# A gated recurrence over 64 steps: the low part of r*h from a scan, an estimated z for the state's high part, z*hh ahead of the state's scan

## The chip, the cores and the metric

The kernel runs on the 8 cores of one Trainium2 chip, each with its own 16 of the 128 sequences; the cores exchange nothing. The metric is the device time of the slowest core in microseconds (us), median of several runs. A core has TensorE (PE, matmuls; PEld is its weight loads), VectorE (DVE), ScalarE (ACT), GpSimd (POOL) and SyncE (SP, which issues the DMAs).

## The reference, cut to what matters

```
vz, vr, vh = video @ C_z + b_z, video @ C_r + b_r, video @ C + b
xz, xr, xh = seq @ W_z, seq @ W_r, seq @ W          # 64 steps, 256 -> 256
def step(h, (xzt, xrt, xht)):
    z  = sigmoid(xzt + h @ U_z + vz)
    r  = sigmoid(xrt + h @ U_r + vr)
    hh = tanh(xht + (r * h) @ U + vh)
    return (1 - z) * h + z * hh
out = x + all 64 states
```

The state h has 256 units for each of the 16 sequences of a core: 128 partitions by 2 halves by 16, that is 32 columns. Each step depends on the one before, so a core does 64 steps one after the other.

## The kernel before

**Numbers in parts.** The matmuls of the recurrence take 16-bit inputs, so a 32-bit value is split in a high part (16 bits) and a low part (what is left). `h @ U` becomes h_hi·U_hi + h_hi·U_lo + h_lo·U_hi, and `(r*h) @ U` the same with rh_hi and rh_lo. Each product is 4 matmuls (2 halves in, 2 halves out). The state is held times 4096.

**The trick of the estimates.** The high part does not have to be the exact rounding of the value: any number near it will do, if the low part is value minus that number. So the high parts are made early from estimates. From h_hi·U_hi alone comes `r_guess`, and rh_hi = r_guess * h_hi. From rh_hi·U_hi alone comes `hh_guess`, and h_hi = z * hh_guess * 4096 + (1-z) * h. Only the low parts need exact r and hh.

**One step** t (1 to 62), with the lines of the profile:

- PE: 4 matmuls for hh_guess (L386, into `hh_ps`), 8 with rh_hi for hh (L363), up to two of the projection x·W of a later chunk (L408), then, once `rh_lo` is there, 4 with rh_lo (L355), and what is left of the step's projections. Once `h_hi` is there: 4 for r_guess (L386, into `r_ps`), 8 for r and 8 for z with h_hi (L363); once the scan's row is there, 4 for r (L355) and 4 for z (L376) with h_lo.
- ACT: r (L582, into PSUM), z (L585), hh_guess (L591), `z_state` = 4096*z (L594, `factors` in the profile), hh (L605, into `terms`), r_guess (L612), and now and then a copy that seeds sums (L529, L543) or rounds x (L521).
- DVE: `rh` = h*r, `minus_s` = (z-1)*h (L700), `rh_lo` = rh - rh_hi, `q_guess` = 4096*z*hh_guess, a piece of other work (a low part of x, L718, or half an output), `h_hi` = q_guess - minus_s (`frames<-q_guess,minus_s`), `s_less_hi` = -minus_s - h_hi (`terms<-minus_s,frames`), the **scan** (L760), `q` = z_state*hh, `rh_hi` = r_guess*h_hi (`frames<-r_guess,frames`), `h_all` = q - minus_s, and the output y = h/4096 + x (L710). Those without a line are `combine`, L690.

**The scan** is one VectorE instruction over 64 elements. Its `factors` are pairs (0, z_state), its `terms` pairs (hh, s_less_hi). It goes state = factor*state + term, so every second result is z_state*hh + s_less_hi, which is h_lo. It takes the place of two dependent operations.

**Order.** Each engine runs its own list in the order of the code, and waits for semaphores on its way. Time is divided in 4 chunks of 16 steps. While a chunk's recurrence runs, its steps do the next chunk's projection, 36 matmuls of 256 columns, as `FILLERS`: in steps 1 to 15, 17 to 31 and 33 to 47, 2 or 3 each. Steps 48 to 62 have in their place one matmul of zeros (L419). Dictionaries (`SEED_STEPS`, `X_HI_STEPS`, `X_LO_PIECES`, `HALVED_BEFORE`, `BLOCK_STEPS`) tell which step does what of the other work. Step 0 and step 63 stand outside the loop.

## Time and profile before

| | |
|---|---|
| runs | 147.5, 147.07, 149.18 us; median 147.5 |
| profiled execution | 147.87 us; spans of the 8 cores 143.5 to 146.1 us |
| slowest core | core 1, span 146.1 us, mean granted TensorE clock 0.963 of full speed |
| busy on core 1 | PE 131.2 us (90%), PEld 109.3 (75%), DVE 117.9 (81%), ACT 78.3 (54%), POOL 3.6 (2%) |
| chain that ended last | PE 52%, DVE 31%, ACT 5%, DMA 5%, issue 4% |

The profiled execution is 0.4 us over the median, and 1.8 us of it lie outside core 1's span. The granted clock is at full speed from the fourth of the page's 40 slices on; before that the inputs are loaded. Busy shares say little here: matmuls overlap in the rows, so PE reads as busy 90% while it often waits. What counts is the length of one step, and which chain of waits sets it. In the timelines a merged row of four matmuls shows the first one's start.

### The profile page before, as it was taken

Reading aid. Unit: us, or ns where it says so; the run is one execution under the profiler, and the core shown is the slowest. Engines: PE = TensorE matmul, PEld = TensorE weight load, DVE = VectorE, ACT = ScalarE, POOL = GpSimd, SP = SyncE. Lnnn points to the kernel's source line nnn. Section 1 sums busy time; section 2 is a strip of 40 time slices with the busy share of each in tenths; the row PEclk is TensorE's granted clock in tenths of the full one; section 3 lists DMA queues with packets and bytes.
Section 4 is the critical chain, followed back from the end, with each engine's and each line's share of the span. In section 5 each row is a group of like instructions: output and inputs, shape, how many; then the busy total and the mean of one; then the engine's idle time right before and its main releaser. Section 6 shows DMA issues by size and latency. Waiting matters only on the chain.

```text
span 146.1 us, 7311 instructions; the slowest of 8 cores (143.5 to 146.1 us)
## 1 busy us (share of the span) xinstructions
PE 131.2 (90%) x2967; PEld 109.3 (75%) x2967; DVE 117.9 (81%) x761; ACT 78.3 (54%) x437; POOL 3.6 (2%) x9
## 2 busy tenths in 40 slices
PE   7749999999999989999999899999999888888882
PEld 2349898888888778888788778788888666677661
DVE  0544857888898999888998889888888898888883
ACT  3013935565465566665655666754556464645451
POOL 2005200000000000000000000000000000000000
PEclk9975589999999999999999999999999999999999
DMA  4898000000000020000000010000000100000000
GB/s 134 201 289 282 33 0 4 7 2 4 4 0 7 4 76 0 4 2 7 4 4 0 31 52 4 0 4 7 2 4 4 72 4 2 4 4 4 32 29 20
DMA packets 2914, 4.94 MB, mean 34 GB/s; under 512 B 704, under 2 KB 832, under 8 KB 2880
## 3 DMA queue, kind: packets, MB, share of 16 engines
q1 hardware_dynamic: 2880, 4.48, 10.2%
q8 instruction: 23, 0.38, 1.1%
q14 instruction: 11, 0.09, 0.2%
HBM read 3.43 MB, written 1.05 MB: 31 GB/s over the span
## 4 chain that ended last, share of the span: by engine, by line
PE 52%; DVE 31%; ACT 5%; DMA 5%; issue 4%; SPq 1%; DVEq 0%
PE pre L363 16%; PE pre L355 11%; PE pre L408 9%; PE r_ps L386 7%; DVE rh L690 6%; DVE frames L690 5%; ACT r_ps L582 5%; DMA c_raw<-c 5%; DVE minus_s L700 4%; DVE rh_lo L690 4%; DVE q_guess L690 3%; PE pre L419 3%; PE hh_ps L427 2%; DVE y_sb L710 2%; DVE row L760 2%
## 5 line engine op out<-in xcount | busy, mean ns | idle before, releaser
L363 PE MATMUL pre<-frames,u_hi 128*128 128x48 f16 x756 | 45.2, 183 | 0.0
L363 PE MATMUL pre<-frames,u_lo 128*128 128x48 f16 x756 | 45.1, 183 | 0.0
L363 PEld LDWEIGHTS pre<-frames,u_hi 128*128 128x128 f16 x756 | 32.4, 96 | 0.0
L363 PEld LDWEIGHTS pre<-frames,u_lo 128*128 128x128 f16 x756 | 32.4, 96 | 0.0
L605 ACT ACTIVATE terms<-pre 128x32 f32<-128x32 f32 x64 | 12.9, 202 | 24.8 <-PE pre L355 23.6
L760 DVE TENSOR_TENSOR_SCAN row<-factors,terms 128x64 f16<-128x64 f32 x62 | 18.1, 291 | 6.4
L355 PEld LDWEIGHTS pre<-rh_lo,u_hi 128*128 128x128 f16 x252 | 10.4, 96 | 14.9 <-DVE rh_lo L690 13.2
L582 ACT ACTIVATE r_ps<-pre 128x32 f32<-128x32 f32 x63 | 11.5, 182 | 18.7 <-PE pre L355 16.6
L355 PE MATMUL pre<-rh_lo,u_hi 128*128 128x16 f16 x252 | 16.3, 173 | 5.4 <-DVE rh_lo L690 5.4
L386 PE MATMUL r_ps<-frames,u_hi 128*128 128x48 f16 x248 | 16.6, 185 | 2.9 <-DVE frames L690 1.4
L612 ACT ACTIVATE r_guess<-r_ps 128x32 f32<-128x32 f32 x62 | 12.3, 198 | 10.0 <-PE r_ps L386 3.9
L386 PEld LDWEIGHTS r_ps<-frames,u_hi 128*128 128x128 f16 x248 | 10.5, 96 | 8.7 <-DVE frames L690 3.4
L355 PE MATMUL pre<-row,u_hi 128*128 128x16 f16 x252 | 16.3, 173 | 0.0
L386 PE MATMUL hh_ps<-frames,u_hi 128*128 128x48 f16 x248 | 16.0, 183 | 0.2 <-DVE frames L690 0.2
L710 DVE SCALAR_TENSOR_TENSOR y_sb<-h_all,x_sb 128x32 f32<-128x32 f32 (+2 forms) x76 | 14.0, 185 | 1.9
L376 PE MATMUL pre<-row,u_hi 128*128 128x48 f16 (+1 forms) x252 | 15.4, 179 | 0.0
L690 DVE SCALAR_TENSOR_TENSOR rh<-h_all,r_ps 128x32 f32<-128x32 f32 x63 | 11.9, 189 | 3.1 <-ACT r_ps L582 1.7
L594 ACT ACTIVATE factors<-z 128x32 f32<-128x32 f32 x62 | 14.2, 229 | 0.0
L690 DVE SCALAR_TENSOR_TENSOR terms<-minus_s,frames 128x32 f32<-128x32 f32 x62 | 12.0, 194 | 2.1
L408 PE MATMUL pre<-x_hi,w_hi 128*128 128x256 f32 x48 | 12.9, 346 | 0.0
L585 ACT ACTIVATE z<-pre 128x32 f32<-128x32 f32 x64 | 12.7, 198 | 0.4 <-PE pre L408 0.2
L419 PE MATMUL pre<-const-float32-0.0 128*128 128x512 f16 x29 | 12.0, 500 | 0.8 <-PEq L816 0.8
(65 smaller groups left out, 234.4 us busy)
## 6 DMA issues: line engine op xcount, KB each, us to landing
x_sb<-x_t SPq DMA_DIRECT2D x4, 256.0 KB, 8.9
u_raw<-u SPq DMA_DIRECT2D x3, 256.0 KB, 3.3
c_raw<-c SPq DMA_DIRECT2D x3, 256.0 KB, 6.9
w_raw<-w SPq DMA_DIRECT2D x3, 256.0 KB, 8.8
out<-y_sb SPq DMA_DIRECT2D x3, 256.0 KB, 2.0
out<-y_sb SPq DMA_DIRECT2D x1, 192.0 KB, 1.9
out<-y_sb SPq DMA_DIRECT2D x1, 48.0 KB, 1.6
small_sb<-small SPq DMA_DIRECT2D x1, 19.0 KB, 6.0
```

What stands on the lines that cost most here:

```text
L355: mm = nc.tensor.matmul(sums(t, g)[:, m], weights[:, g, k, m * P:(m + 1) * P], moving[:, k], start=False, stop=last and k == NC - 1, skip_ ...
L363: mm = nc.tensor.matmul(out_wide, weights[:, g, k, m * P:(m + 1) * P], framed[name][:, k, part], start=False, stop=False, skip_group_check ...
L376: mm = nc.tensor.matmul(bank[:, at - before:at + B + behind], u_hi[:, g, k, m * P:(m + 1) * P], h_lo_row[:, start - before:start + B + beh ...
L386: mm = nc.tensor.matmul(out_wide, u_hi[:, g, k, m * P:(m + 1) * P], framed[name][:, k, part], start=False, stop=False, skip_group_check=True)
L408: mm = nc.tensor.matmul(chunk_sums(c, g, m), weights[:, g, k, m * P:(m + 1) * P], chunk_of(moving, c)[:, :, k], start=False, stop=False, s ...
L419: return nc.tensor.matmul(bank[:], zero.to_broadcast([P, P]), zero.to_broadcast([P, 512]), start=True, stop=True)
L582: nc.scalar.activation(r, sums(t, R), ACT.Sigmoid, scale=back_r).then_inc(r_ready, 1)
L594: nc.scalar.activation(z_state, z[:], ACT.Copy, scale=STATE).then_inc(z_state_ready, 1)
L605: nc.scalar.activation(hh, sums(t, H), ACT.Tanh, scale=back_h).then_inc(hh_ready, 1)
L690: return nc.vector.scalar_tensor_tensor(out=place, in0=a, scalar=scale, in1=b, op0=ALU.mult, op1=op)
L710: return nc.vector.scalar_tensor_tensor(out=y, in0=h, scalar=scale, in1=x, op0=ALU.mult, op1=ALU.add)
L760: nc.vector.tensor_tensor_scan(scanned.rearrange("p kb two -> p (kb two)"), factors[:].rearrange("p k b two -> p (k b two)"), terms[:].rea ...
```

## The change

- **rh_lo by a scan.** `rh` is gone. r now goes to SBUF, in `rh_terms` beside `minus_rh_hi` = -rh_hi, which ScalarE makes from rh_hi. `h_all` becomes every second element of `h_wide`, whose other elements are zeros. A scan with factors (0, h) and terms (r, -rh_hi) gives h*r - rh_hi, in 16 bits, in `rh_row`.
- **An estimate of z.** ScalarE takes `z_guess` from the sums of z before the part with h_lo is added. PE does z's 8 matmuls with h_hi ahead of r's, and waits for `z_guess_ready` before it adds z's last 4. h_hi of the next step now comes from z_guess: q_guess = 4096*z_guess*hh_guess less `minus_s_guess` = (z_guess-1)*h. The exact `minus_s` is made after q_guess.
- **z*hh ahead of the scan.** `q` is issued between hh and the scan, and `h_all` right behind the scan, ahead of `rh_hi`.
- **Tables.** Projections start in steps 2, 18 and 34, so 36 matmuls fall on 14 steps; the seeding copies of ScalarE stand ahead of hh and on other steps; outputs and low parts of x are spread otherwise. GpSimd clears `h_wide` in the start.

```diff
+        h_wide = sb("h_wide", [P, T, NC, B, 2])
+        h_all = h_wide[:, :, :, :, 1]
...
+        rh_terms = sb("rh_terms", [P, NC, B, 2])
+        r, minus_rh_hi = rh_terms[:, :, :, 0], rh_terms[:, :, :, 1]
+        rh_row = sb("rh_row", [P, NC, B, 2], F16)
+        rh_lo = rh_row[:, :, :, 1]
...
-        SEED_STEPS = {-1: (H, 0), 0: (H, 1), 1: (R, 0), 3: (R, 1), 4: (Z, 0), 5: (Z, 1)}
+        SEED_STEPS = {0: (H, 0), 1: (H, 1), 3: (R, 0), 4: (R, 1), 5: (Z, 0), 7: (Z, 1)}
...
-            steps = range((c - 1) * CHUNK + 1, c * CHUNK)
+            steps = range((c - 1) * CHUNK + 2, c * CHUNK)
...
+            nc.gpsimd.memset(h_wide[:, :, :, :, 0].rearrange("p t m b -> p (t m b)"), 0.0).then_inc(frames_ready, 1)
...
                 times_u_guess(t + 1, R, "h_hi").then_inc(r_guess_summed, 1)
+                times_u_framed(t + 1, Z, u_hi, "h_hi")
+                times_u_framed(t + 1, Z, u_lo, "h_hi").then_inc(z_guess_summed, 1)
                 times_u_framed(t + 1, R, u_hi, "h_hi")
                 times_u_framed(t + 1, R, u_lo, "h_hi")
-                times_u_framed(t + 1, Z, u_hi, "h_hi")
-                times_u_framed(t + 1, Z, u_lo, "h_hi")
                 pe.wait_ge(h_lo_ready, t + 1)
                 times_u(t + 1, R, u_hi, h_lo, last=True).then_inc(r_summed, 1)
+                if t + 1 < T - 1:
+
+                    pe.wait_ge(z_guess_ready, t)
                 times_u_h_lo(t + 1, Z).then_inc(z_summed, 1)
...
+            def take_minus_rh_hi(t):
+                act.wait_ge(rh_hi_ready, t)
+                nc.scalar.activation(minus_rh_hi, rh_hi, ACT.Copy, scale=-1.0).then_inc(minus_rh_hi_ready, 1)
...
+                    if t + 1 < T - 1:
+                        act.wait_ge(z_guess_summed, t)
+                        nc.scalar.activation(z_guess[:], sums(t + 1, Z), ACT.Sigmoid,
+                                             scale=back_z).then_inc(z_guess_ready, 1)
+                    take_minus_rh_hi(t + 1)
...
-            def rh_low_and_minus_s(t):
-                h_old = h_all[:, t - 1]
-                dve.wait_ge(r_ready, t)
-                if t == 1 or t - 1 in BLOCK_STEPS:
-
-                    dve.wait_ge(h_made, h_count(t - 1))
-                combine(rh[:], h_old, r, ALU.mult).then_inc(rh_made, 1)
-                dve.wait_ge(gates_ready, z_count(t))
-                nc.vector.scalar_tensor_tensor(out=minus_s[:], in0=z[:], scalar=1.0, in1=h_old, op0=ALU.subtract,
-                                               op1=ALU.mult).then_inc(s_made, 1)
-                dve.wait_ge(rh_made, rh_count(t))
-                combine(rh_lo[:], rh[:], rh_hi[:], ALU.subtract).then_inc(rh_lo_ready, 1)
...
+            def low_of_rh(t):
+
+                if t == 1:
+                    dve.wait_ge(minus_rh_hi_ready, 1)
+                else:
+                    dve.wait_ge(r_ready, t)
+                scan(rh_row[:].rearrange("p k b two -> p (k b two)"), h_wide[:, t - 1], rh_terms[:]
+                     ).then_inc(rh_lo_ready, 1)
+
+            def kept(place, z, t):
+                return nc.vector.scalar_tensor_tensor(out=place, in0=z, scalar=1.0, in1=h_all[:, t - 1],
+                                                      op0=ALU.subtract, op1=ALU.mult)
...
-                rh_low_and_minus_s(t)
+                low_of_rh(t)
...
-                z_times(q_guess[:], hh_guess[:]).then_inc(s_made, 1)
+                z_times(q_guess[:], hh_guess[:], z[:] if t == 1 else z_guess[:]).then_inc(s_made, 1)
+                kept(minus_s[:], z[:], t)
+
+                dve.wait_ge(s_made, q_guess_count(t))
+                combine(h_hi[:], q_guess[:], minus_s_guess[:], ALU.subtract).then_inc(h_made, 1)
...
                 dve.wait_ge(hh_ready, t + 1)
+                combine(q[:], z_state, hh, ALU.mult).then_inc(h_made, 1)
                 dve.wait_ge(h_made, s_less_hi_count(t))
-                nc.vector.tensor_tensor_scan(scanned.rearrange("p kb two -> p (kb two)"),
...
-                combine(q[:], z_state, hh, ALU.mult).then_inc(h_made, 1)
-                dve.wait_ge(r_guess_ready, t)
-                combine(rh_hi[:], r_guess[:], h_hi[:], ALU.mult).then_inc(rh_made, 1)
+                scan(scanned.rearrange("p kb two -> p (kb two)"), factors[:], terms[:]).then_inc(h_lo_ready, 1)
                 dve.wait_ge(h_made, q_count(t))
                 combine(h_all[:, t], q[:], minus_s[:], ALU.subtract).then_inc(h_made, 1)
+                dve.wait_ge(r_guess_ready, t)
+                combine(rh_hi[:], r_guess[:], h_hi[:], ALU.mult).then_inc(rh_hi_ready, 1)
...
+                if t + 1 < T - 1:
+                    dve.wait_ge(z_guess_ready, t)
...
+                    kept(minus_s_guess[:], z_guess[:], t + 1).then_inc(s_made, 1)
```

On VectorE, one step of the third chunk, before (from hh's successor, the scan, to the next one):

```order
L760 SCALAR_TENSOR_TENSOR row<-factors,terms 128x64
L690 SCALAR_TENSOR_TENSOR q<-factors,terms 128x32
L690 SCALAR_TENSOR_TENSOR frames<-r_guess,frames 128x2x16
L690 SCALAR_TENSOR_TENSOR h_all<-q,minus_s 128x32
L710 SCALAR_TENSOR_TENSOR y_sb<-h_all,x_sb 128x64
L690 SCALAR_TENSOR_TENSOR rh<-h_all,r_ps 128x32
L700 SCALAR_TENSOR_TENSOR minus_s<-z,h_all 128x32
L690 SCALAR_TENSOR_TENSOR rh_lo<-rh,frames 128x32
L690 SCALAR_TENSOR_TENSOR q_guess<-z,hh_guess 128x32
L718 TENSOR_TENSOR x_lo<-x_sb,x_hi 128x32
L690 SCALAR_TENSOR_TENSOR frames<-q_guess,minus_s 128x2x16
L690 SCALAR_TENSOR_TENSOR terms<-minus_s,frames 128x32
```

The same stretch with the change, from `q` on (L707 is the scan's helper, for both scans):

```order
L701 SCALAR_TENSOR_TENSOR q<-factors,terms 128x32
L707 SCALAR_TENSOR_TENSOR row<-factors,terms 128x64
L701 SCALAR_TENSOR_TENSOR h_wide<-q,minus_s 128x32
L701 SCALAR_TENSOR_TENSOR frames<-r_guess,frames 128x2x16
L727 SCALAR_TENSOR_TENSOR y_sb<-h_wide,x_sb 128x32
L719 SCALAR_TENSOR_TENSOR minus_s_guess<-z_guess,h_wide 128x32
L707 SCALAR_TENSOR_TENSOR rh_row<-h_wide,rh_terms 128x64
L701 SCALAR_TENSOR_TENSOR q_guess<-z_guess,hh_guess 128x32
L719 SCALAR_TENSOR_TENSOR minus_s<-z,h_wide 128x32
L701 SCALAR_TENSOR_TENSOR frames<-q_guess,minus_s_guess 128x2x16
L735 TENSOR_TENSOR x_lo<-x_sb,x_hi 128x32
L701 SCALAR_TENSOR_TENSOR terms<-minus_s,frames 128x32
```

Two operations behind r have become one scan, q has moved ahead of the other scan, h_hi no longer stands behind the piece of x_lo, and the number of operations in a step is the same, 12.

On ScalarE, one step from z_state to z_state, before, with what each waits for:

```order
L594 ACTIVATE factors<-z 128x32 [waits gates_ready]
L605 ACTIVATE terms<-pre 128x32 [waits hh_summed]
L612 ACTIVATE r_guess<-r_ps 128x32 [waits r_guess_summed]
L529 COPY pre<-v 128x256 [waits gates_ready]
```

and with the change:

```order
L605 ACTIVATE factors<-z 128x32 [waits gates_ready]
L538 COPY pre<-v 128x256 [waits hh_ready]
L618 ACTIVATE terms<-pre 128x32 [waits hh_summed]
L628 ACTIVATE r_guess<-r_ps 128x32 [waits r_guess_summed]
L632 ACTIVATE z_guess<-pre 128x32 [waits z_guess_summed]
L530 ACTIVATE rh_terms<-frames 128x32 [waits rh_hi_ready]
L591 ACTIVATE rh_terms<-pre 128x32 [waits r_summed]
```

The copy has moved ahead of hh, and two operations, z_guess and -rh_hi, stand ahead of r, each with a wait of its own.

## Rows read from the trace of the kernel before

**Rows 1.** The page's part 4: the chain of waits, shares by line, core 1
```profile
PE pre L363 16%; PE pre L355 11%; PE pre L408 9%; PE r_ps L386 7%; DVE rh L690 6%; DVE frames L690 5%; ACT r_ps L582 5%; DMA c_raw<-c 5%; DVE minus_s L700 4%; DVE rh_lo L690 4%; DVE q_guess L690 3%; PE pre L419 3%; PE hh_ps L427 2%; DVE y_sb L710 2%; DVE row L760 2%
```

**Rows 2.** The scan by source: count, min/median/max ns, first and last start
```profile
L760 DVE TENSOR_TENSOR_SCAN row<-factors,terms x62: 291/291/292, 24.1 to 142.0; 128x64 f16<-128x64 f32 x62
```

**Rows 3.** Timeline, VectorE, step 33: start us, duration us, instruction
```profile
84.83 0.19 DVE L690 SCALAR_TENSOR_TENSOR rh<-h_all,r_ps 128x32 f32<-128x32 f32 x1 [0.26 <-ACT r_ps L582]
84.95 0.19 DVE L700 SCALAR_TENSOR_TENSOR minus_s<-z,h_all 128x32 f32<-128x32 f32 x1
85.06 0.19 DVE L690 SCALAR_TENSOR_TENSOR rh_lo<-rh,frames 128x32 f16<-128x32 f32 x1
85.17 0.18 DVE L690 SCALAR_TENSOR_TENSOR q_guess<-z,hh_guess 128x32 f32<-128x32 f32 x1
85.38 0.19 DVE L690 SCALAR_TENSOR_TENSOR frames<-q_guess,minus_s 128x32 f16<-128x32 f32 x1
85.61 0.20 DVE L690 SCALAR_TENSOR_TENSOR terms<-minus_s,frames 128x32 f32<-128x32 f32 x1
85.91 0.29 DVE L760 TENSOR_TENSOR_SCAN row<-factors,terms 128x64 f16<-128x64 f32 x1
86.12 0.17 DVE L690 SCALAR_TENSOR_TENSOR q<-factors,terms 128x32 f32<-128x32 f32 x1
86.20 0.18 DVE L690 SCALAR_TENSOR_TENSOR frames<-r_guess,frames 128x32 f16<-128x32 f32 x1
```

**Rows 4.** Timeline, ScalarE, the same stretch
```profile
84.62 0.18 ACT L582 ACTIVATE r_ps<-pre 128x32 f32<-128x32 f32 x1
...
84.83 0.20 ACT L591 ACTIVATE hh_guess<-hh_ps 128x32 f32<-128x32 f32 x1
...
85.60 0.20 ACT L605 ACTIVATE terms<-pre 128x32 f32<-128x32 f32 x1 [0.42 <-PE pre L355]
...
86.04 0.38 ACT L529 COPY pre<-v 128x256 f32<-128x256 f32 x1
```

**Rows 5.** Timeline, TensorE, the same stretch (x4: four matmuls, the first one's start)
```profile
84.32 0.26 PE L355 MATMUL pre<-row,u_hi 128*128 128x16 f16 x4
...
84.54 0.26 PE L386 MATMUL hh_ps<-frames,u_hi 128*128 128x48 f16 x4
...
84.84 0.50 PE L408 MATMUL pre<-x_hi,w_hi 128*128 128x256 f32 x2
85.31 0.26 PE L355 MATMUL pre<-rh_lo,u_hi 128*128 128x16 f16 x4
85.42 0.37 PE L408 MATMUL pre<-x_hi,w_hi 128*128 128x256 f32 x1
85.63 0.27 PE L386 MATMUL r_ps<-frames,u_hi 128*128 128x48 f16 x4
85.75 0.26 PE L363 MATMUL pre<-frames,u_hi 128*128 128x48 f16 x4
...
86.26 0.26 PE L355 MATMUL pre<-row,u_hi 128*128 128x16 f16 x4
```

**Rows 6.** Chain of waits in step 33: start us, us, what (q: the sequencer)
```profile
85.61 0.21 DVE terms L690
...
85.84 0.02 DVEq L759
```

**Rows 7.** Who waited for whom: us in total, times, longest us
```profile
PEld pre L355 <- DVE rh_lo L690: 13.2, 49, 0.5
...
ACT u_hi L555 <- DVE scales L654: 5.8, 1, 5.8
```

**Rows 8.** Timeline, the last step's r and its matmuls with rh_lo
```profile
142.61 0.18 ACT L582 ACTIVATE r_ps<-pre 128x32 f32<-128x32 f32 x1 [0.33 <-PE pre L355]
...
143.30 0.26 PE L355 MATMUL pre<-rh_lo,u_hi 128*128 128x16 f16 x4 [0.37 <-DVE rh_lo L690]
```

**Rows 9.** Timeline, GpSimd, the first clearing in the start
```profile
0.72 0.36 POOL L337 MEMSET frames<- 128x320 f16 x1 [0.29 <-POOLq L816]
```

More of the change, by code:

```diff
@@ L620, in _ @@
                     seed(c + 1, g, half * HALF, HALF)
-                if at == CHUNK - 1 and c + 2 < CHUNKS:
-                    g, half = SEED_STEPS[-1]
-                    seed(c + 2, g, half * HALF, HALF)
+                act.wait_ge(hh_summed, t + 1)
+                nc.scalar.activation(hh, sums(t, H), ACT.Tanh, scale=back_h).then_inc(hh_ready, 1)
+                if t == 0:
+                    seed_guess(0, H)
+                if t % GROUP == GROUP - 2 and t + GROUP < T:
+                    seed_guess(t // GROUP + 1, H)
+                if 0 < t < T - 1:
+                    act.wait_ge(r_guess_summed, t)
+                    nc.scalar.activation(r_guess[:].rearrange("p m b -> p (m b)"), guess_sums(t + 1, R), ACT.Sigmoid,
+                                         scale=back_r).then_inc(r_guess_ready, 1)
+                    if t + 1 < T - 1:
[3 more added lines that the diff above has]
+                    take_minus_rh_hi(t + 1)
         @block.vector
@@ L676, in _ @@
             dve.wait_ge(scales_ready, 3)
-            dve.wait_ge(frames_ready, 3)
+            dve.wait_ge(frames_ready, 4)
             scaled(u_hi, u_raw, OF_U, R, u_hi_ready)
@@ L721, in _ @@
             dve.wait_ge(x_hi_ready, part_count(1))
-            for start in range(CHUNK, 2 * CHUNK, GROUP):
-                low_of_x(start, GROUP)
+            for start, n in ((0, 4), (4, 4), (8, 4), (12, 2), (14, 2)):
+                low_of_x(CHUNK + start, n)
             dve.wait_ge(gates_ready, z_count(0))
@@ L751, in _ @@
                     low_of_x(*X_LO_PIECES[t])
-                dve.wait_ge(s_made, q_guess_count(t))
-                combine(h_hi[:], q_guess[:], minus_s[:], ALU.subtract).then_inc(h_made, 1)
                 dve.wait_ge(h_made, h_hi_count(t))
```

85 lines of the change are left out of this document (40 added, 45 removed).

## The prediction

> **What bounds the kernel now.** I read the page's chain first. Its shares go to PE, VectorE and ScalarE lines of the recurrence alike [rows 1]: no engine is the bound, a ring of waits is. The scan starts 62 times between 24.1 and 142.0 us [rows 2], so one step takes (142.0 - 24.1)/61 = 1.933 us, and 61 such steps are 118 of the 146.1 us. The question is what sets 1.933.
>
> Then the timeline of one step, engine by engine, to follow each hand-off. The **h_lo ring**: PE's matmuls with h_lo start at 84.32 [rows 5], r at 84.62 (+0.30) [rows 4], rh at 84.83, minus_s 84.95, rh_lo 85.06, q_guess 85.17, h_hi 85.38, s_less_hi 85.61, the scan 85.91 and its end 86.20 [rows 3], and h_lo's matmuls of the next step 86.26 [rows 5]. That is 1.94, the whole step. So VectorE's own row of seven operations behind r is the bound, and what links s_less_hi to the scan is slow: s_less_hi ends 85.81, the sequencer's wait is at 85.84 [rows 6], the scan at 85.91, 0.10 for a hand-off that takes 0.03 elsewhere (q_guess's end 85.35 to h_hi 85.38) [rows 3].
>
> A **second way** to the scan is nearly as long: rh_lo ends 85.25, its matmuls start 85.31, hh 85.60 and ends 85.80 [rows 3 to 5], the same moment as s_less_hi; with a hand-off of 0.03 it would be some 0.07 shorter.
>
> A **third** is PE's list. From h_lo's matmuls at 84.32 on PE has work without a gap until the two L408 matmuls at 84.84; each of these takes 0.21 (85.42 to 85.63) [rows 5]. So PE is free for rh_lo's matmuls at 84.84 + 0.42 = 85.26, and they started at 85.31. PE's slack is 0.05. PE waited for rh_lo in 49 of the steps, 13.2 us in all by the weight loads [rows 7], most of it in steps with fewer matmuls.
>
> **The change, part by part.** All lengths count from h_lo's matmuls, x = 0.
>
> *rh_lo by a scan.* It removes rh and rh_lo (84.83 to 85.25, 0.42 with minus_s between) and puts one scan of 0.29 there [rows 2, 3]. r goes to SBUF: ScalarE's r into PSUM took 0.18, its results for SBUF 0.20 [rows 4], so 0.02 of the gain goes back.
>
> *z*hh ahead of the scan.* q waits for hh (0.03), and the scan follows q. No row shows a scan behind an operation that is still under way. Bounds: 0.08, the distance from q to the operation behind it [rows 3], and 0.20, if the scan starts 0.03 after q's end (0.17 + 0.03). I take 0.08, since it is the same q, in the same form, and the scan itself lets q start 0.21 after its start, 0.08 before its end. The scan now has one wait instead of two; the 0.10 falls away.
>
> The **low ring** then is 0.30 (to r) + 0.20 + 0.03 + 0.29 (scan) + 0.06 (to PE) + 0.30 (to hh) + 0.20 + 0.03 + 0.08 (q to scan) + 0.29 + 0.06 = **1.84**.
>
> *PE's floor.* In a step with two projections ahead of rh_lo's matmuls, those can't start before 0.52 + 0.42 = 0.94. In the low ring they would be ready at 0.30 + 0.20 + 0.03 + 0.29 + 0.06 = 0.88. So PE takes over: 0.94 + 0.29 (a group that didn't wait, 84.54 to hh_guess at 84.83) [rows 4, 5] + 0.20 + 0.03 + 0.08 + 0.29 + 0.06 = **1.89**. With the new table each of 14 steps in three chunks has two or three, 42 steps in all. A third one stands behind rh_lo's matmuls and puts r_guess's to 0.94 + 0.10 + 0.21 = 1.25. h_hi is ready for PE about then: hh_guess starts at 0.51 [rows 4], ends 0.71, q_guess 0.74, h_hi 0.95 to 1.14, PE 1.20.
>
> *The estimate of z.* It takes z, minus_s and rh_lo off the way to h_hi, and the s_less_hi way becomes short: h_hi ends 1.14, s_less_hi is done by 1.4 even with a piece of x between, and hh ends at 0.94 + 0.29 + 0.20 = 1.43. But it adds a wait on PE, of z's last four matmuls for z_guess, and behind those stand hh_guess's. This makes a **z ring**: z's matmuls to hh_guess's 0.10, to hh_guess 0.29, 0.20, 0.03, q_guess to h_hi 0.21, h_hi 0.19, to PE 0.06, r_guess's four 0.12, z's eight to z_guess 0.10 + 0.29, z_guess 0.20, to PE 0.06 [rows 3 to 5]: 1.85, and 0.01 for the gap behind a waiting matmul (0.12 against 0.10). **1.86**, above the low ring, below PE's floor. It bounds the 19 steps of the 61 that have no projections; the matmul of zeros fits in their gap.
>
> *-rh_hi on ScalarE*, 61 times in the loop. rh_hi moves behind h_all, from 0.05 ahead of x [rows 3, 5] to about 0.03 ahead, and ends at 0.16; -rh_hi starts 0.19, and r, which it stands ahead of, is due at 0.30. From r to hh_guess, two operations on, ScalarE took 0.21 [rows 4], so 0.10 each, and r is late by 0.01 at most. In a step with projections PE's 0.06 cover it. I cost it at nothing. rh_hi's end + 0.06 = 0.22 against 0.21, when PE comes to hh_guess's matmuls: a tie too. Without that cover all that follows on PE moves with it, one for one.
>
> *The seeding copies*, now ahead of hh: ScalarE is free from about 0.75 to 1.23 in such a step, and a copy of 256 takes 0.38 [rows 4]. Nothing.
>
> *VectorE's load.* The step keeps 12 operations, with a scan more; the last one ahead of the low ring's scan is done by x + 0.3, and r ends at 0.50. Nothing.
>
> *The start and the end.* GpSimd clears 2048 elements of h_wide; 320 took 0.36 [rows 9], so at most 2.3 us, and VectorE meets that wait only behind the scales, for which ScalarE has waited 5.8 us [rows 7]. Nothing. Step 1 already waits for a z_guess: 0.1 more. In the last step r to rh_lo's matmuls took 142.61 to 143.30, 0.69 [rows 8]; now 0.20 + 0.03 + 0.29 + 0.06 = 0.58: 0.1 less.
>
> **The sum.** 42 steps x (1.933 - 1.89) = 1.8; 19 x (1.933 - 1.86) = 1.4; first and last cancel. 3.2 us less. I take 3.1, since the three ties can only lose. The profiled execution becomes 147.87 - 3.1 = 144.8; it stands 0.4 over the median of 147.5, on which this is **144.4 us**, 2.1% less. Where one step slips by 0.01, the whole slips by 0.6.
>
> **The rivals.**
>
> *A. The ties lose.* Three things come within 0.02 of each other on PE: hh_guess's matmuls against rh_hi, z's against z_guess (1.25 + 0.12 + 0.39 + 0.20 + 0.06 = 2.02 against 1.89 + 0.11 = 2.00), r against -rh_hi. If z's wait is met, the gap behind it and the 0.02 push the floor to 1.91, and the other steps to 1.90. Gain 42 x 0.02 + 19 x 0.03 = 1.4, so **146.1**. For it: in steps with three projections the numbers above already say late. Against: the next step's scan moves too, which gives the room back. Chance 0.2.
>
> *B. The scan does not overlap q* (the other side). If the scan starts only when q has ended, it starts 0.17 to 0.20 behind q, not 0.08. PE's floor becomes 1.98 to 2.01, the low ring 1.93 to 1.96. Then 42 steps lose 0.05 to 0.08 each and 19 lose 0 to 0.03: 2 to 4 us more, **149.5 to 151.5**. It decides from 0.04 of lost overlap on. For it: all 62 scans started 0.10 after the operation ahead had ended, so no row shows one that overlaps. Against: q and what follows it, in every step, and q behind the scan. Chance 0.12. The Trainium skill has a rule this way, in "VectorE: DVE Perf Modes", section "The DRAIN you can't avoid": the next operation doesn't issue until the pipeline of the one before has emptied, though one that isn't held starts earlier. By the first half this change would be slower; the rows show the second half, 0.08 behind an operation of 0.17.
>
> *C. PE is no floor.* If two of the L408 matmuls take less than 0.42 here, all steps go at 1.84 to 1.86: 61 x 0.08 = 4.9, **142.6**. For it: nothing but that the rows of PE are modelled at their ends. Against: 0.21 between starts. Chance 0.06.
>
> *D. The estimates change nothing*, because ScalarE with two more operations and two more waits a step hands r on later by as much as the scan saves (0.1): **147.5**. For it: z_guess and -rh_hi now stand ahead of r in one list. Against: ScalarE was busy 54% of the time and rests 0.4 ahead of hh. Chance 0.08.
>
> My forecast has 0.54, with 143.2 to 145.6 as its own range: the bounds of the ties to one side, and steps without projections at 1.84 and a floor of 1.88 to the other.
>
> **Range and chances.** 142.9 to 147.9 leaves out B, and half of C, and what I haven't thought of; it takes in D and A. A faster result by over 2% is one under 144.6, which is in the midst of my forecast: 0.6 of that, C, and a little of A give 0.42; I say 0.44. Slower by over 2% (over 150.4) is the upper half of B: 0.06. The rest, 0.50, is within 2%, which is about what a measurement of this kernel can tell from no change.
>
> **What the new profile would show.** If I'm right: the distance between scans of a step is 1.88 to 1.90 in steps 2 to 15, 18 to 31, 34 to 47 and 1.84 to 1.87 in the others; rh_lo's matmuls in the first kind start without a wait right behind L408's (now L410), and in the second kind wait for the scan of rh; the scan starts 0.08 after q; z's last matmuls wait for z_guess at the end of the last chunk. Rival B shows as q to scan 0.17 or more; A as a wait of PE for z_guess in steps with three projections, and hh_guess's matmuls later than 0.22; C as steps all alike; D as r starting more than 0.30 behind its matmuls, with -rh_hi ending ahead of it. The prediction would be wrong if the new order made a ring I haven't followed, above all through rh_hi, which is made last on VectorE and is wanted first on PE.

## The result, and the profile after

The changed kernel took **145.95 us** (median of 4 runs, 145.3 to 146.27), the kernel before 147.83 beside it (4 runs). The ratio is 0.9888, 95% interval [0.9852, 0.9924]. A second measurement, later and beside 17 runs of the kernel before, gave 145.49 us and 0.9877 [0.9849, 0.9905]. The change gains 1.9 us by the medians (1.7 by the ratio), where I had forecast 3.1, and it stays within 2% of the kernel before. The profiled execution took 145.3 us. Its page, from the top, the row of the granted clock and the chain of part 4:

```profile
span 143.5 us, 7356 instructions; the slowest of 8 cores (140.4 to 143.5 us)
PE 131.6 (92%) x2967; PEld 112.6 (78%) x2967; DVE 116.7 (81%) x748; ACT 101.7 (71%) x561; POOL 5.8 (4%) x10
...
PEclk9965589999999999999999968999999999999997
...
DVE 63%; ACT 15%; PE 13%; DMA 4%; issue 3%; SPq 1%
DVE rh_row L707 13%; DVE frames L701 11%; ACT rh_terms L530 10%; DVE row L707 8%; DVE q_guess L701 7%; DVE q L701 7%; DVE terms L701 6%; PE pre L410 5%; ACT rh_terms L591 4%; DVE minus_s L719 4%; DMA c_raw<-c 4%; DVE h_wide L701 3%; PE hh_ps L429 2%; DVE x_lo L735 2%; PE pre L365 1%
```

Beside [rows 1] the chain has moved from PE (52%) to VectorE and ScalarE. And in the clock's row slices 24 and 25 show a 6 and an 8, where the page of before has only nines.

The length that I compare from here on is **the loop**: from the start of hh in step 0 to that of hh in step 63 (the first and the last `terms<-pre` of ScalarE), on each core. It leaves out the start, in which cores differ by up to 3 us in both kernels. Before it is 122.96 to 123.16 us on the eight cores, median 123.13. After it is 120.74 to 120.84 on seven of them, and 121.63 on core 1, the slowest. So an undisturbed core gains **2.3 us**, and core 1 has 0.8 on top. I had forecast 3.2 for this stretch.

From hh of one step to hh of the next (medians of the eight cores; I name the stretch by the step in which it begins), there are three kinds of step. Most take 1.87 to 1.89, whether they hold projections or not. Every fourth (2, 6, 10 and so on) takes 1.95. The stretches that end in steps 16 and 17 or 32 and 33, which have neither projections nor zeros, take 1.85 to 1.86, and so do those into steps 48 and 49; the stretches from 17 and from 33 take 1.92. Before, all of them take 1.93 to 1.94, the mean of [rows 2].

**One step, hand-off by hand-off.** The timeline of VectorE, core 1, in step 43 (start us, duration us, instruction), to set beside [rows 3]. It follows a fourth step, so its r is late; the ring that I read from it is as long as in the others:

```profile
101.93 0.19 DVE L701 SCALAR_TENSOR_TENSOR frames<-r_guess,frames 128x32 f16<-128x32 f32 x1
...
102.50 0.29 DVE L707 TENSOR_TENSOR_SCAN rh_row<-h_wide,rh_terms 128x64 f16<-128x64 f32 x1 [0.18 <-ACT rh_terms L591]
102.79 0.19 DVE L701 SCALAR_TENSOR_TENSOR q_guess<-z_guess,hh_guess 128x32 f32<-128x32 f32 x1
...
103.02 0.19 DVE L701 SCALAR_TENSOR_TENSOR frames<-q_guess,minus_s_guess 128x32 f16<-128x32 f32 x1
...
103.24 0.19 DVE L701 SCALAR_TENSOR_TENSOR terms<-minus_s,frames 128x32 f32<-128x32 f32 x1
103.42 0.19 DVE L701 SCALAR_TENSOR_TENSOR q<-factors,terms 128x32 f32<-128x32 f32 x1
103.53 0.28 DVE L707 TENSOR_TENSOR_SCAN row<-factors,terms 128x64 f16<-128x64 f32 x1
```

ScalarE in the same step, to set beside [rows 4]:

```profile
101.90 0.20 ACT L632 ACTIVATE z_guess<-pre 128x32 f32<-128x32 f32 x1
102.16 0.23 ACT L530 ACTIVATE rh_terms<-frames 128x32 f32<-128x32 f16 x1
102.29 0.18 ACT L591 ACTIVATE rh_terms<-pre 128x32 f32<-128x32 f32 x1
...
102.56 0.20 ACT L602 ACTIVATE hh_guess<-hh_ps 128x32 f32<-128x32 f32 x1
...
103.19 0.20 ACT L618 ACTIVATE terms<-pre 128x32 f32<-128x32 f32 x1 [0.28 <-PE pre L357]
...
103.78 0.20 ACT L632 ACTIVATE z_guess<-pre 128x32 f32<-128x32 f32 x1
```

And TensorE, to set beside [rows 5]:

```profile
101.92 0.26 PE L357 MATMUL pre<-row,u_hi 128*128 128x16 f16 x4
...
102.16 0.26 PE L378 MATMUL pre<-row,u_hi 128*128 128x48 f16 x4
...
102.27 0.26 PE L388 MATMUL hh_ps<-frames,u_hi 128*128 128x48 f16 x4
...
102.57 0.49 PE L410 MATMUL pre<-x_lo,w_hi 128*128 128x256 f32 x2
...
102.89 0.26 PE L357 MATMUL pre<-rh_row,u_hi 128*128 128x16 f16 x4
...
103.27 0.27 PE L388 MATMUL r_ps<-frames,u_hi 128*128 128x48 f16 x4
...
103.87 0.26 PE L357 MATMUL pre<-row,u_hi 128*128 128x16 f16 x4
...
104.03 0.26 PE L378 MATMUL pre<-row,u_hi 128*128 128x48 f16 x4
```

The z ring is there to be read: z_guess ends at 102.10, z's last matmuls 102.16, hh_guess's 102.27, hh_guess 102.56, q_guess 102.79, h_hi 103.02 to 103.21, r_guess's matmuls 103.27, z_guess 103.78 to 103.98, z's last matmuls 104.03. That is 1.87. The two L410 matmuls and the group with rh_lo behind them start 0.32 to 0.33 apart in all (102.57, 102.89), where I had counted 0.42. q to the scan is 0.11, where I had 0.08.

**The fourth step.** h_hi on VectorE and the group that waits for it on PE, in step 42, core 1, then the wait's own row by source (a semaphore instruction of PE's sequencer; count, min/median/max ns):

```profile
101.07 0.19 DVE L701 SCALAR_TENSOR_TENSOR frames<-q_guess,minus_s_guess 128x32 f16<-128x32 f32 x1
...
101.41 0.21 PE L388 MATMUL r_ps<-frames,u_hi 128*128 128x48 f16 x2
L501 PEldq EVENT_SEMAPHORE  x17: 51/51/51, 22.7 to 139.2; - x17
```

h_hi ends at 101.26 and the matmuls start at 101.41: 0.15. In step 43, above, it is 103.21 to 103.27: 0.06. L501 is the wait for h_hi. It is an instruction by itself 17 times, in step 1 and in each fourth step, where r_guess's matmuls wait for two semaphores: first in the code the seeding of r's bank (long done), then h_hi (the late one). In the other steps this wait stands alone, and there is no such row.

The kernel before has the same two waits in the same order, in the same 17 steps (its line is L499):

```profile
L499 PEldq EVENT_SEMAPHORE  x17: 51/51/51, 23.8 to 141.7; - x17
```

There too these matmuls start 0.15 behind h_hi's end, against 0.06 in the other steps, and yet its fourth steps take 1.93 like the rest. So the delay is not new. The change put h_hi's way to PE on the ring that sets the step, and only then did the delay cost time.

**The clock.** Busy time of each engine and the granted clock (the column behind POOL) in two stretches of core 1, then one of core 0 at the same time:

```profile
80.00:83.60 3.60, 3.03 (x88) 2.57 (x85) 3.25 (x24) 3.16 (x18) 0.00 (x0) 0.99 0.20 75
83.60:87.00 3.40, 3.40 (x70) 3.21 (x67) 2.52 (x17) 2.25 (x13) 0.00 (x0) 0.50 0.02 5
```
```profile
83.60:87.00 3.40, 3.29 (x87) 2.91 (x83) 2.97 (x21) 3.01 (x17) 0.00 (x0) 1.00 0.01 2
```

Core 1 fell from 2.4 to 1.2 GHz for 3.4 us, right behind the two steps without projections. The stretches from steps 33 and 34 took 2.55 and 2.21 in place of 1.92 and 1.95, which is 0.9 us. Core 0 went through the same steps at the full clock. In the profile of before no core falls in the middle; its slowest core:

```profile
PEclk9975589999999999999999999999999999999999
```

Its clock is at half in the start too, and at full speed from the seventh slice on (not from the fourth).

### The profile page after: what moved, and what is told of

It is laid out like the page before. It is cut to its first block, busy times and chain, and to the rows that moved or that the text cites. A ratio compares the mean times of both kernels' runs of the same rounds, so it can differ in the third digit from the quotient of the medians.

```text
span 143.5 us, 7356 instructions; the slowest of 8 cores (140.4 to 143.5 us)
## 1 busy us (share of the span) xinstructions
PE 131.6 (92%) x2967; PEld 112.6 (78%) x2967; DVE 116.7 (81%) x748; ACT 101.7 (71%) x561; POOL 5.8 (4%) x10
## 4 chain that ended last, share of the span: by engine, by line
DVE 63%; ACT 15%; PE 13%; DMA 4%; issue 3%; SPq 1%
DVE rh_row L707 13%; DVE frames L701 11%; ACT rh_terms L530 10%; DVE row L707 8%; DVE q_guess L701 7%; DVE q L701 7%; DVE terms L701 6%; PE pre L410 5%; ACT rh_terms L591 4%; DVE minus_s L719 4%; DMA c_raw<-c 4%; DVE h_wide L701 3%; PE hh_ps L429 2%; DVE x_lo L735 2%; PE pre L365 1%
## 5 line engine op out<-in xcount | busy, mean ns | idle before, releaser
L365 PE MATMUL pre<-frames,u_lo 128*128 128x48 f16 x756 | 45.6, 184 | 0.0
L707 DVE TENSOR_TENSOR_SCAN rh_row<-h_wide,rh_terms 128x64 f16<-128x64 f32 x63 | 18.4, 292 | 11.5 <-ACT rh_terms L591 10.4
L357 PE MATMUL pre<-rh_row,u_hi 128*128 128x16 f16 x252 | 16.3, 173 | 3.0 <-DVE rh_row L707 0.6
L707 DVE TENSOR_TENSOR_SCAN row<-factors,terms 128x64 f16<-128x64 f32 x62 | 17.6, 283 | 0.0
L530 ACT ACTIVATE rh_terms<-frames 128x32 f32<-128x32 f16 x63 | 14.6, 232 | 3.8 <-DVE frames L701 0.3
L378 PE MATMUL pre<-row,u_hi 128*128 128x48 f16 (+1 forms) x252 | 16.3, 183 | 0.0
L357 PEld LDWEIGHTS pre<-rh_row,u_hi 128*128 128x128 f16 x252 | 10.5, 97 | 7.3 <-DVE rh_row L707 5.2
L410 PE MATMUL pre<-x_hi,w_hi 128*128 128x256 f32 x48 | 13.4, 360 | 0.0
L591 ACT ACTIVATE rh_terms<-pre 128x32 f32<-128x32 f32 x63 | 12.1, 192 | 1.6 <-PE pre L357 1.5
L410 PE MATMUL pre<-x_hi,w_lo 128*128 128x256 f32 x48 | 12.6, 331 | 0.0
```

The costliest lines, as they stand in the source:

```text
L357: mm = nc.tensor.matmul(sums(t, g)[:, m], weights[:, g, k, m * P:(m + 1) * P], moving[:, k], start=False, stop=last and k == NC - 1, skip_ ...
L365: mm = nc.tensor.matmul(out_wide, weights[:, g, k, m * P:(m + 1) * P], framed[name][:, k, part], start=False, stop=False, skip_group_check ...
L378: mm = nc.tensor.matmul(bank[:, at - before:at + B + behind], u_hi[:, g, k, m * P:(m + 1) * P], h_lo_row[:, start - before:start + B + beh ...
L410: mm = nc.tensor.matmul(chunk_sums(c, g, m), weights[:, g, k, m * P:(m + 1) * P], chunk_of(moving, c)[:, :, k], start=False, stop=False, s ...
L530: nc.scalar.activation(minus_rh_hi, rh_hi, ACT.Copy, scale=-1.0).then_inc(minus_rh_hi_ready, 1)
L591: nc.scalar.activation(r, sums(t, R), ACT.Sigmoid, scale=back_r).then_inc(r_ready, 1)
```

## The experiments

The theories that they stand for: (1) the pair of waits costs what the fourth steps lose, because the late wait stands second; (2) it is not the waits but ScalarE's seeding copies in those steps; (3) the steps without work on PE let the clock fall; (4) the z ring binds, and where q stands brings nothing. Each ratio is to runs of the kernel before made beside that kernel (medians 147.4 to 147.8). "Loop" in the table is the median of 8 cores, in the profiled execution; the steps are its medians from step 3 on, without the stretches from 17 and 33.

| run | us | ratio, 95% interval | loop, us | fourth steps, us | others, us |
|---|---|---|---|---|---|
| before | 147.83 | 1 | 123.13 | 1.93 | 1.93 |
| after | 145.95 | 0.989 [0.985, 0.992] | 120.81 | 1.94-1.96 | 1.85-1.89 |
| swap | 144.74 | 0.980 [0.972, 0.988] | 120.43 | 1.87-1.88 | 1.85-1.88 |
| seedlate | 146.64 | 0.996 [0.992, 0.999] | 122.08 | 2.03-2.04, from 50 on 1.95 | 1.85-1.88, from 51 on some 1.97 |
| fill | 145.66 | 0.987 [0.979, 0.994] | 120.79 | 1.95 | 1.85-1.88 |
| swapfill | 144.18 | 0.977 [0.971, 0.983] | 119.50 | 1.87-1.88 | 1.86-1.89 |
| noz | 143.89 | 0.976 [0.972, 0.980] | 119.47 | 1.87-1.88 | 1.87-1.88, step 3 1.93 |
| nors | 151.53 | 1.030 [1.024, 1.036] | 126.48 | 1.99 | 1.99 |
| scanonly | 147.10 | 0.999 [0.995, 1.002] | 122.77 | 1.95, once 2.26 | 1.91, once 2.05 |
| scanfirst | 144.20 | 0.980 [0.974, 0.986] | 119.51 | 1.87-1.88 | 1.86-1.88 |
| zlate | 146.16 | 0.990 [0.985, 0.994] | 121.75 | 1.93-1.98 | 1.90-1.94, from 47 on 1.85-1.86 |
| zlate_scanfirst | 143.12 | 0.970 [0.967, 0.974] | 118.78 | 1.93-1.98 | 1.82-1.87 |
| early_r | 141.82 | 0.962 [0.960, 0.964] | 117.22 | 1.82-1.88 | 1.82-1.87 |

**swap: the late wait first.**

```diff
+                pe.wait_ge(h_made, h_hi_count(t))
                 if t == 1 or t % GROUP == GROUP - 2:
                     pe.wait_ge(guess_seeded[R], ...)
-                pe.wait_ge(h_made, h_hi_count(t))
```

> The changed kernel with one edit: ahead of r_guess's matmuls in steps 2, 6, 10, ... PE waits for h_hi first in the code and for the seeded sums second, instead of the other way round. Theory 1 (the long steps come from the pair of waits): in the changed kernel every fourth step takes 1.95 instead of 1.88, and there r_guess's matmuls start 0.146 behind h_hi's end instead of 0.057, with a wait of the sequencer between that is for h_hi. If the wait that stands second becomes the sequencer's and the first rides on the weight load, the swap makes the late one the cheap one: 15 steps of 1.95 become 1.88, the span of a core with no clock fall shrinks by 1.1 us, the time by about 1 us, ratio to before 0.981. Theory 2 (the copy of hh's sums, which now stands ahead of r_guess on ScalarE, makes them long): every fourth step stays at 1.95 and the time is that of the changed kernel, ratio 0.989.

The fourth steps came to 1.88, and these matmuls now start 0.06 behind h_hi's end in every step at the full clock. On the cores without a fall of the clock the loop is 119.47 to 119.60, **1.3 us less** than after's. Four groups of r_guess on PE, core 1, one step apart, now evenly:

```profile
98.43 0.27 PE L388 MATMUL r_ps<-frames,u_hi 128*128 128x48 f16 x4
...
100.31 0.27 PE L388 MATMUL r_ps<-frames,u_hi 128*128 128x48 f16 x4
...
102.18 0.27 PE L388 MATMUL r_ps<-frames,u_hi 128*128 128x48 f16 x4
...
104.06 0.27 PE L388 MATMUL r_ps<-frames,u_hi 128*128 128x48 f16 x4
```

Two lines in another order, and nothing else, are worth 1.3 us: some 0.075 in each of the 15 fourth steps from 6 on, and 0.12 in steps 1 and 2. That ScalarE's copies stand where they stood already speaks against theory 2. But in this profile five of the eight cores had a fall of the clock in the middle, and their loops are 120.4 to 122.0, so only part of the gain arrived in the time.

**seedlate: ScalarE's copy for h behind r_guess.**

```diff
-                if t % GROUP == GROUP - 2 and t + GROUP < T:
-                    seed_guess(t // GROUP + 1, H)
...
                                          scale=back_r).then_inc(r_guess_ready, 1)
+                    if t % GROUP == GROUP - 2 and t + GROUP < T:
+                        seed_guess(t // GROUP + 1, H)
```

> The changed kernel with one edit: ScalarE's copy of hh's sums (steps 2, 6, 10, ...) stands behind r_guess, as in the kernel before, instead of between hh and r_guess. Theory 2 (this copy makes every fourth step long): 1.95 becomes 1.88 in 15 steps, 1 us less. Theory 1 (the pair of waits on PE): r_guess can't start earlier, since its matmuls don't, and z_guess comes 0.1 later, because the copy now stands ahead of it: the steps of 1.95 become 2.0 or more, and the time rises by 0.5 to 1.5 us.

The fourth steps became longer, 2.03 to 2.04, up to step 46. From step 50 on they stay at 1.95, and some of the steps behind them take 1.97. The copy was in nobody's way where it stood, and is where it stands now. Theory 2 falls.

**fill: one matmul of zeros of 512 columns in steps 16, 17, 32, 33; swapfill: that and swap.**

```diff
+                if t in (16, 17, 32, 33):
+                    nc.tensor.matmul(pre[t // CHUNK % 2][R][:]..., zero.to_broadcast([P, P]),
+                                     zero.to_broadcast([P, 512]), start=False, stop=False, ...)
```

> The changed kernel with one matmul of zeros of 512 columns more in each of steps 16, 17, 32 and 33, behind rh_lo's matmuls, where there are no projections (the zeros are added to sums of r, which they leave as they are). Theory 3 (the slowest core is slow because PE's granted clock falls to half in the middle of the recurrence, right behind the two steps without projections): the fall at 83.6 to 87.0 us is gone on all cores, no core has a mean clock near 0.946, and the slowest core is 0.5 to 1 us faster; the steps themselves stay at 1.88, since PE is idle at that place. Rival: the fall comes from elsewhere (it is on one or two of eight cores, and on different ones): it is seen again in some core, and the time is that of the changed kernel.

> Both edits, the swapped waits and the four matmuls of zeros. By theories 1 and 3: all steps 1.87 to 1.89, no fall of the clock in the middle, and 2 us less than the changed kernel, ratio to before 0.975. By the rivals alone 0.989. If only one of the two holds, 0.982.

With fill no core's clock fell in the middle, and all eight loops are 120.65 to 120.97. With swapfill seven loops are 119.46 to 119.51, 3.6 us under before's. The eighth, core 4, fell to half from 22.7 to 29.6 us, at the loop's beginning, where this edit does nothing, and took 122.0. So the zeros took the falls away behind steps 17 and 33: there were 1 and 1 such cores in the two profiles of the changed kernel and 5 in swap, and none in fill and swapfill. The mean clocks of all executions say the same. A core with a fall on top of that of the start has 0.935 to 0.950, the others 0.956 and above (this does not tell where it fell); of the first kind are 9 of 64 cores in the changed kernel and 10 of 32 in swap, and none of 32 in fill. But the other half of theory 3, that the empty steps bring the fall, is not shown: seedlate has the same empty steps, and there it is 1 core of 80, and none in its profile. What else it takes, no run tells. A fall at the beginning is a thing of its own. The time of fill against after (0.987 against 0.989) is within the intervals, so no gain in time is shown for it.

noz, nors, scanfirst and zlate go out from swapfill, which has the pair of waits mended and no falls in the middle. scanonly goes out from the kernel before.

**noz: the estimate of z undone.** q_guess and h_hi take z and minus_s as before; z_guess, its wait on PE and minus_s_guess are gone.

```diff
-                if t + 1 < T - 1:
-                    pe.wait_ge(z_guess_ready, t)
                 times_u_h_lo(t + 1, Z).then_inc(z_summed, 1)
...
-                combine(h_hi[:], q_guess[:], minus_s_guess[:], ALU.subtract).then_inc(h_made, 1)
+                combine(h_hi[:], q_guess[:], minus_s[:], ALU.subtract).then_inc(h_made, 1)
```

> The estimate of z undone alone: h_hi comes from the exact z (minus_s first, then q_guess, h_hi), no z_guess on ScalarE, no wait of PE for it; the scan for rh_lo and z*hh ahead of the state's scan stay. The z ring is gone. h_hi comes later: r's scan at 0.53, minus_s 0.74, q_guess 0.84, h_hi 1.06 to 1.26, s_less_hi, behind the piece of x or y, to 1.48, q and the scan behind it. Theory: 1.90 to 1.92 a step, 2 us more than with the estimate, ratio 0.99. Rival (the estimate brings nothing, since its ring is as long as what it replaces): 1.87 to 1.88, ratio 0.977.

The rival held: the loop is 119.47 against 119.50, and the estimate of z brings nothing here. The ring that takes the z ring's place, over rh_hi, -rh_hi, r, the scan of rh, minus_s, q_guess and h_hi, is as long as that one: in noz's trace r starts 0.33 behind h_lo's matmuls, held by -rh_hi, and q_guess 0.11 behind hh_guess's end, behind the scan and minus_s.

**nors: the scan for rh_lo undone.**

```diff
-                scan(rh_row[:]..., h_wide[:, t - 1], rh_terms[:]).then_inc(rh_lo_ready, 1)
+                combine(rh[:], h_all[:, t - 1], r, ALU.mult).then_inc(rh_made, 1)
+                dve.wait_ge(rh_made, t)
+                combine(rh_lo, rh[:], rh_hi[:], ALU.subtract).then_inc(rh_lo_ready, 1)
```

> The kernel with the waits swapped and the clock filled, with one part undone: rh_lo is made by two operations (rh = h*r, then rh - rh_hi) as before, and ScalarE makes no -rh_hi. Theory 'the scan carries the gain': the way r, rh, minus_s or nothing, rh_lo costs 0.21 + 0.19 = 0.40 in place of 0.29, so rh_lo's matmuls come 0.10 later, at 0.97 to 1.00 behind h_lo's in place of 0.89, and with them hh and the next scan: steps of 1.92 to 1.98, ratio 0.995 to 1.01. Rival 'other parts carry it': without -rh_hi r starts earlier by up to 0.04 and q_guess with it, and steps stay at 1.87 to 1.90, ratio 0.975 to 0.985.

7.0 us more in the loop, 1.99 a step: past the end of what I expected. VectorE, core 6:

```profile
96.10 0.19 DVE L703 SCALAR_TENSOR_TENSOR rh<-h_wide,rh_terms 128x32 f32<-128x32 f32 x1 [0.17 <-ACT rh_terms L596]
96.33 0.20 DVE L703 SCALAR_TENSOR_TENSOR rh_row<-rh,frames 128x32 f16<-128x32 f32 x1
```

Two dependent operations take 0.43 (96.10 to 96.53), the scan 0.29. Without the scan the rest of the new order is 3.3 us slower in the loop than the kernel before (126.48 against 123.13). I put that down to q ahead of the scan and r by way of SBUF, which lengthen the low ring; no run takes them apart. In this order, then, the scan carries the whole gain and pays for these.

**scanonly: the kernel before, with the scan for rh_lo and -rh_hi on ScalarE alone.** The edit is the first part of the change's diff.

> The kernel before with one part alone: rh_lo by the scan, with -rh_hi from ScalarE and r in SBUF; no estimate of z, q behind the scan, the tables of before. Theory 'the way over minus_s, q_guess, h_hi, s_less_hi is as long as the one over rh_lo': minus_s now stands behind the scan, q_guess starts at 0.85 behind h_lo's matmuls as before, and the steps stay at 1.91 to 1.93, ratio 0.99 to 1.00. Rival 'the scan alone is the whole gain': the way over hh binds and steps come to 1.87 to 1.89, ratio 0.975 to 0.985.

The step is 1.91, as expected: q_guess then still waits for minus_s behind the scan. Every fourth is 1.95, and there are two long ones, 2.05 and 2.26. In the longer of them, the same step 46 on all eight cores, VectorE stood still for 0.4 us ahead of the state's scan with nothing in the trace that it waited for; its cause stays open. In an ordinary step the scan of the state still starts 0.10 behind s_less_hi's end (1.46 to 1.56 behind h_lo's matmuls in step 38), on a pair of waits as in [rows 6]. So the scan for rh_lo by itself is no gain that can be measured (0.999). In swapfill undoing the same scan costs 7.0 us. So something else of the change has to stand beside the scan. Of the parts, the estimate of z (noz) and q ahead of the scan (scanfirst) can each be taken away without loss; no run takes away both and leaves the rest, so which of them lets the scan's gain through stays open.

**scanfirst, zlate, and both.** If two rings are tied, shortening one brings nothing as long as the other stands, and something once the other is open. The low ring is shortened by putting the scan ahead of q again (scanfirst). The z ring is shortened by moving z's last matmuls, with their wait, behind hh_guess's, and z behind hh_guess on ScalarE (zlate).

```diff
-                combine(q[:], z_state, hh, ALU.mult).then_inc(h_made, 1)
                 dve.wait_ge(h_made, s_less_hi_count(t))
                 scan(scanned..., factors[:], terms[:]).then_inc(h_lo_ready, 1)
+                combine(q[:], z_state, hh, ALU.mult).then_inc(h_made, 1)
```
```diff
                 times_u_guess(t, H, "rh_hi").then_inc(hh_guess_summed, 1)
+                if t > 1:
+                    pe.wait_ge(z_guess_ready, t - 1)
+                    times_u_h_lo(t, Z).then_inc(z_summed, 1)
```

> All four of this call start from the kernel with both edits (swapped waits, four matmuls of zeros), whose steps take 1.872 to 1.88 and whose ratio to before was 0.977. This one undoes one part of the change: the scan stands ahead of z*hh again, with rh_hi behind that and h_all last, the order of the kernel before. Theory 4 (the z ring sets the step: z's last matmuls wait for z_guess, hh_guess's stand behind them, h_hi and z_guess follow from those, 0.10 + 0.295 + 0.20 + 0.03 + 0.23 + 0.19 + 0.06 + 0.51 + 0.20 + 0.06 = 1.875): the low ring gets up to 0.09 shorter, but the z ring isn't touched, so the step stays 1.875 and the time too, ratio 0.977. Rival (the low ring, 1.86 with the scan 0.11 behind z*hh, sets it, as it is only 0.01 to 0.02 shorter): the steps fall to 1.80, 4 us less, 0.95.

> One edit of another kind: z's last four matmuls (and the wait for z_guess) stand behind hh_guess's, and ScalarE takes hh_guess ahead of z. That opens the z ring: hh_guess's matmuls wait for rh_hi alone. But it puts z's four between hh_guess's and the rest, 0.1 of PE's list more between h_lo's matmuls and rh_lo's. Theory 4 with the low ring and PE's list right behind it: rh_lo's matmuls start at 0.945 instead of 0.891, and with z*hh ahead of the scan the step is 0.945 + 0.28 + 0.20 + 0.03 + 0.11 + 0.285 + 0.06 = 1.91: 1.90 to 1.91 in all steps with projections, 1.5 us more than 0.977, so 0.985 to 0.99. Rival (the z ring is all there is): steps fall to 1.86 or less.

> Both: z's last matmuls behind hh_guess's, and the scan ahead of z*hh. By theory 4 neither helps alone and the two together do: 0.945 + 0.28 + 0.20 + 0.03 + 0.29 + 0.06 = 1.81 a step, 3.7 us less than the kernel they start from, ratio 0.952. By the rivals the gain is that of one of them: 0.95 if the low ring alone counted (then scanfirst has it too), 0.97 if the z ring alone did.

Scan first alone: 119.51 against 119.50. zlate alone: 121.75, since the low ring got four more matmuls ahead of rh_lo's. Both: **118.78**, 0.7 under swapfill, with most steps at 1.82 to 1.86. So the same edit, scan first, brings nothing from swapfill and 3.0 us from zlate: with the z ring closed the low ring's length does not matter, with it open it does. I had expected 1.81 for all steps and 3.7 us; a good part is missing because every fourth was 1.93 to 1.98. The rows of PE's group and of ScalarE's copy that it needs, core 0, step of that kind and the next:

```profile
98.42 0.27 ACT L556 COPY r_ps<-pre 128x128 f32<-128x128 f32 x1
98.43 0.19 DVE L707 SCALAR_TENSOR_TENSOR frames<-q_guess,minus_s_guess 128x32 f16<-128x32 f32 x1
...
98.84 0.26 PE L388 MATMUL r_ps<-frames,u_hi 128*128 128x48 f16 x4
...
100.37 0.19 DVE L707 SCALAR_TENSOR_TENSOR frames<-q_guess,minus_s_guess 128x32 f16<-128x32 f32 x1
...
100.62 0.27 PE L388 MATMUL r_ps<-frames,u_hi 128*128 128x48 f16 x4
```

From h_hi's start to the matmuls it is 0.41 in the first, 0.25 in the second. The copy ends at 98.69, after h_hi (98.62), so it has become the late one of the pair, and it stands second. From its end to the matmuls it is 0.15 again.

**early_r: that copy ahead of z_state.**

```diff
-                if 0 < t < T - 1:
-                    act.wait_ge(gates_ready, z_count(t))
-                    nc.scalar.activation(z_state, z[:], ACT.Copy, scale=STATE)...
...
                     seed_guess(t // GROUP + 1, R)
+                if 0 < t < T - 1:
+                    act.wait_ge(gates_ready, z_count(t))
+                    nc.scalar.activation(z_state, z[:], ACT.Copy, scale=STATE)...
```

> The fastest so far (z's last matmuls behind hh_guess's, and the scan ahead of z*hh; 143.12 us, ratio 0.970) with one edit: in each fourth step ScalarE's seeding copy for r's estimate stands ahead of z_state, not behind it. Theory: in those steps r's first matmuls wait for that copy (1.35 in place of 1.25), and the step takes 1.93 to 1.98; with the copy earlier it takes 1.83 to 1.86 like the others, 15 x 0.10 = 1.5 us less: ratio 0.958 to 0.962. Rival: the copy, 0.38 long, then holds up z_state or hh, and those steps stay at 1.93 or more, ratio 0.970 or above.

The loop is 117.17 to 117.27 on all eight cores, 1.56 less. At **141.82 us, ratio 0.962 [0.960, 0.964]**, it is faster than both kernels: 5.6 us under the kernel before, almost three times the change's own gain. The chain of its page by engine:

```profile
PE 61%; DVE 26%; DMA 5%; ACT 3%; issue 2%; SPq 1%; DVEq 0%
```

PE has most of the chain again, and projections show in the steps once more: those without take 1.82, those with them up to 1.88.

**after2** is the changed kernel again, beside these.

> The changed kernel again, as the measure for the three beside it. Expected 145 to 146.3 us, ratio to the kernel before 0.985 to 0.992; steps of 1.87 to 1.88 us with every fourth at 1.95, and on one or two cores a fall of the granted clock somewhere between steps 32 and 35.

Loops of 120.63 to 120.82 on seven cores. Core 4 fell to half the clock at 83.5 us, in the same two steps (2.62 and 2.20), and was the slowest, with a span of 143.7.

## Why the prediction was wrong

The sum said 3.2 us in the loop; it is 2.3 on undisturbed cores. Step by step:

- **PE's floor, 42 steps at 1.89: wrong, to my disadvantage and by the wrong reading of a row.** I took 0.21 for each L408 matmul, from 85.42 to 85.63 [rows 5]. But at 85.63 PE started r_guess's matmuls, which wait for h_hi, and h_hi ended at 85.57 [rows 3]; the 0.21 was that wait. Two of them and what follows start 0.32 to 0.33 apart in all (102.57 to 102.89), not 0.42. PE comes to them 0.05 later than I had it, at 0.57 in an ordinary step, since z's last matmuls wait for z_guess, and is free at 0.57 + 0.33 = 0.90, not at 0.94. That takes 0.04 off the 1.89, and PE's list binds no more than the rings do.
- **The z ring, 1.86: right in its mechanism, 0.01 short.** 1.87 in the rows above, hand-off by hand-off, and it holds for all ordinary steps, not only for the 19 without projections. With all 61 steps at 1.87 the change would have gained 61 x (1.933 - 1.87) = 3.8 us.
- **Not in the sum: the pair of waits, 1.3 us.** This is the step that failed, and the largest. The z ring has 0.06 from h_hi to PE in every step. In each fourth one it is 0.15, as long as the late wait stands second; swap gives the 1.3 back. It was there to be found before: L499, the row above, stood in the kernel before, and [rows 3] and [rows 6] show on VectorE the scan 0.10 behind s_less_hi's end with a sequencer's wait (L759) between them. I read that as slow, wrote that it "falls away" with the second wait, and did not ask where else an instruction waits for two.
- **q to the scan, 0.08: it is 0.11.** It lengthens the low ring to 1.87. With the z ring at 1.87 that cost nothing, but it is the reason that the two rings are tied, as scanfirst, zlate and both of them show.
- **-rh_hi ahead of r: nothing, as forecast, though r is later than forecast in places.** r starts 0.30 behind its matmuls in the steps with projections, 0.33 in most steps from 50 on, where rh_hi comes later and -rh_hi with it, and 0.37 in step 43 above, behind a fourth step. I had 0.01 at most. It costs nothing where the z ring is the one that sets the step.
- **The start and the end: right within 0.1.** The last step's r to rh_lo's matmuls is 0.56 (0.58 forecast, 0.69 in [rows 8]).
- **The clock: not foreseen.** Spreading 36 matmuls over 14 steps left steps 17 and 33 empty beside 16 and 32, and on 1 of 8 cores in each of the two profiles the clock then fell. That core is the slowest in both, with 0.8 to 1.0 us more in the loop.

So 3.8 with every step at the z ring's 1.87, less 1.3 for the pairs of waits, is 2.5, and 2.3 were measured. What is left is 0.2, of which the stretches from 17 and 33 (1.92) take half. The forecast of 3.1 came from a floor that does not exist (it cost the sum 42 x 0.02 = 0.8) and the omission of a wait (1.3), two errors that in part made up for each other; that the forecast was not further off is luck. Between the loop's 2.3 and the 1.9 of the medians lie 0.4. The fallen cores are one candidate, but fill, in which no clock fell in the middle, took 145.66, also 1.8 under its runs of before; so these 0.4 stay open.

**The rivals.** A named 146.1, and 145.95 came, but not by its mechanism. Its sign is there: z's last matmuls do wait for z_guess, and hh_guess's start 0.26 behind h_lo's in an ordinary step, later than 0.22. But that lost 0.01, and the steps with three projections took 1.87 to 1.89, not 1.91; that its number fits is luck. C, which I gave 0.06, had the right condition: two of these matmuls take 0.33, PE is no floor, and steps with and without projections are alike. Its 142.6 did not come, because the rings are 1.87, not 1.84 to 1.86, and because of the pairs of waits. B is refuted: the scan starts 0.11 behind q, which is 0.19 long, so it overlaps. The Trainium skill says in "VectorE: DVE Perf Modes", section "The DRAIN you can't avoid", that the next operation waits until the pipeline has emptied, but that one that isn't held starts earlier; by its first half the scan would have started 0.17 to 0.20 behind q, by its second before q's end. The trace agrees with the second: 103.42 to 103.53. D is refuted by the loop, which is shorter by 2.3, and by r, which starts 0.30 behind its matmuls where projections stand.

**What stays open.** Which cores' clocks fall in the middle, why hardly any do in seedlate, and why some fall near 22.7 us in three kernels and not in the others, no run tells. Nor do I know why a pair of waits costs PE 0.09: the rows show that the late wait, second in the code, becomes an instruction of its own of 0.05, and the rest is not explained.
